# Expert layers: the first product with the weights as stationary operand

## The edit

The expert's first weights are copied to one of two fixed tiles per row tile (by ScalarE in glu and top1, by VectorE in top2) and become the stationary operand, in chunks of 128 columns; the transposed rows are the moving one. The inner layer then stands transposed in PSUM. ScalarE takes it out with bias and ReLU, one instruction per chunk, or VectorE multiplies by the gate, into one of three tiles. The inner transposes, their copies and VectorE's bias addition go. The bias is loaded as columns.

```diff
@@ -367,6 +367,7 @@
 FIRST_GROUP = tuple(t // ROUTED for t in STARTS)
 GROUPS_ROUTED = TILES // ROUTED
 RING = 8
+UC = UP // P
 
 
 def expert_block(nc, core, name, w_up, w_down, gate_w, gate_b, b_up=None, b_down=None, top=2, capacity=None, guard=False, room=None, late=None):
@@ -386,7 +387,8 @@
         gb = st.sb("gate_b", [P, E])
         wu = st.sb("w_up", [P, E * UP])
         wd = st.sb("w_down", [P, E * HC * D])
-        bu, bd = (None, None) if gated else (st.sb("b_up", [P, E * UP]), st.sb("b_down", [P, E * D]))
+        bu, bd = (None, None) if gated else (st.sb("b_up", [P, E * UC]), st.sb("b_down", [P, E * D]))
+        w_here = [st.sb(f"w_up_here{s}", [P, UP]) for s in range(2)]
         y_all = room if room else [st.sb("y", [P, TILES, D])]
         each_holds = TILES // len(y_all)
 
@@ -423,8 +425,7 @@
         g = [st.sb(f"rows{k}", [P, 2, D]) for k in range(2)]
         g_t = [st.sb(f"rows_t{s}", [P, P]) for s in range(2)]
         silu = [st.sb(f"silu{s}", [P, HC * P]) for s in range(2)] if gated else None
-        hid = [st.sb(f"hidden{s}", [P, HC * P]) for s in range(2)]
-        hid_t = [st.sb(f"hidden_t{s}", [P, HC * P]) for s in range(2)]
+        hid = [st.sb(f"hidden{s}", [P, HC * P]) for s in range(3)]
         o = [st.sb(f"out{k}", [P, 2, D]) for k in range(2)]
         back = st.sb("rows_back", [P, RING, top, D])
         if guard:
@@ -433,10 +434,10 @@
 
         ps_g = [st.ps(f"ps_rows{s}", [P, 512]) for s in range(2)]
         ps_u = [st.ps(f"ps_up{s}", [P, 512]) for s in range(2)]
-        ps_h = [st.ps(f"ps_hidden{s}", [P, 512]) for s in range(2)]
+        ps_t = [st.ps(f"ps_y_t{s}", [P, 512]) for s in range(2)]
         ps_o = [st.ps(f"ps_out{s}", [P, 512]) for s in range(2)]
 
-        ps_l, ps_t, (ps_place, ps_count) = ps_u, ps_h, ps_o
+        ps_l, (ps_place, ps_count) = ps_u, ps_o
 
         gate_loaded, weights, numbers, upto_set, upto_ready, own = [st.sem(n) for n in (
             "gate_loaded", "expert_weights_loaded", "numbers_ready", "minus_behind_set", "minus_behind_ready", "vector_steps")]
@@ -446,13 +447,13 @@
         sent = [st.sem(f"part_sent{p}") for p in range(len(PARTS))]
         g_loaded = [st.sem(f"rows_loaded{k}") for k in range(2)]
         stored = [st.sem(f"out_stored{k}") for k in range(2)]
-        g_t_ps, g_t_ready, up_done, silu_ready, hid_ready, hid_t_ps, hid_t_ready, down_done, o_ready = [
-            st.sem(n) for n in ("rows_transposed", "rows_t_ready", "up_done", "silu_ready", "hidden_ready",
-                                "hidden_transposed", "hidden_t_ready", "down_done", "out_ready")]
+        g_t_ps, g_t_ready, w_ready, up_done, silu_ready, hid_ready, down_done, o_ready = [
+            st.sem(n) for n in ("rows_transposed", "rows_t_ready", "w_up_ready", "up_done", "silu_ready", "hidden_ready", "down_done", "out_ready")]
         got = [st.sem(f"rows_back{r}") for r in range(RING)]
         first_added, added, guard_step, passed, passed_v = [st.sem(n) for n in (
             "first_rows_added", "rows_added", "guard_steps", "pool_passed", "vector_passed")]
         weight_loads = 2 if gated else 4
+        act_copies = gated or guard
 
         def experts_at(eng, i):
             _, e = nc.values_load_multi_w_load_instructions(
@@ -469,7 +470,8 @@
                 sp.dma_start(wd[:].rearrange("p (e c f) -> p e c f", e=E, c=HC),
                              w_down.rearrange("e (c p) f -> p e c f", p=P)).then_inc(weights, 16)
                 if not gated:
-                    sp.dma_start(bu[:], b_up.rearrange("(a e) f -> a (e f)", a=1).to_broadcast([P, E * UP])).then_inc(weights, 16)
+                    with nc.allow_non_contiguous_dma("bias columns"):
+                        sp.dma_start(bu[:].rearrange("p (e c) -> p e c", e=E), b_up.rearrange("e (c p) -> p e c", p=P)).then_inc(weights, 16)
                     sp.dma_start(bd[:], b_down.rearrange("(a e) f -> a (e f)", a=1).to_broadcast([P, E * D])).then_inc(weights, 16)
 
                 def load(m):
@@ -568,24 +570,19 @@
 
                 def up(n):
                     pe.wait_ge(g_t_ready, n + 1)
+                    pe.wait_ge(w_ready, n + 1)
                     if n >= 2:
                         pe.wait_ge(hid_ready, n - 1)
-                    nc.tensor.matmul(ps_u[n % 2][:], g_t[n % 2][:], wu[:, bass.ds(expert[n] * UP, UP)], start=True, stop=True).then_inc(up_done, 1)
-
-                def hidden_transposed(n):
+                    for c in range(UC):
+                        last = nc.tensor.matmul(ps_u[n % 2][:, c * P:(c + 1) * P], w_here[n % 2][:, c * P:(c + 1) * P], g_t[n % 2][:], start=True, stop=True)
+                    last.then_inc(up_done, 1)
+
+                def down(n):
                     pe.wait_ge(hid_ready, n + 1)
-                    if n >= 2:
-                        pe.wait_ge(hid_t_ready, n - 1)
-                    for c in range(HC):
-                        last = nc.tensor.transpose(ps_h[n % 2][:, c * P:(c + 1) * P], hid[n % 2][:, c * P:(c + 1) * P], core.ident[:])
-                    last.then_inc(hid_t_ps, 1)
-
-                def down(n):
-                    pe.wait_ge(hid_t_ready, n + 1)
                     if n >= 2:
                         pe.wait_ge(o_ready, n - 1)
                     for c in range(HC):
-                        last = nc.tensor.matmul(ps_o[n % 2][:, 0:D], hid_t[n % 2][:, c * P:(c + 1) * P],
+                        last = nc.tensor.matmul(ps_o[n % 2][:, 0:D], hid[n % 3][:, c * P:(c + 1) * P],
                                                 wd[:, bass.ds(expert[n] * (HC * D) + c * D, D)], start=c == 0, stop=c == HC - 1)
                     last.then_inc(down_done, 1)
 
@@ -608,7 +605,6 @@
                         transpose_rows(n + 2)
                     if n + 1 < QT:
                         up(n + 1)
-                    hidden_transposed(n)
                     if n >= 1:
                         down(n - 1)
                 down(QT - 1)
@@ -634,18 +630,24 @@
                         act.wait_ge(up_done, n - 1)
                     nc.scalar.copy(g_t[n % 2][:], ps_g[n % 2][:, 0:P]).then_inc(g_t_ready, 1)
 
+                def copy_w(n):
+                    if n >= 2:
+                        act.wait_ge(up_done, n - 1)
+                    nc.scalar.copy(w_here[n % 2][:], wu[:, bass.ds(expert[n] * UP, UP)]).then_inc(w_ready, 1)
+
                 def gate(n):
+                    act.wait_ge(up_done, n + 1)
                     if gated:
-                        act.wait_ge(up_done, n + 1)
                         if n >= 2:
                             act.wait_ge(hid_ready, n - 1)
                         nc.scalar.activation(silu[n % 2][:], ps_u[n % 2][:, 0:HC * P], ACT.Silu).then_inc(silu_ready, 1)
-
-                def keep_hidden_t(n):
-                    act.wait_ge(hid_t_ps, n + 1)
-                    if n >= 2:
-                        act.wait_ge(down_done, n - 1)
-                    nc.scalar.activation(hid_t[n % 2][:], ps_h[n % 2][:, 0:HC * P], ACT.Copy if gated else ACT.Relu).then_inc(hid_t_ready, 1)
+                    else:
+                        if n >= 3:
+                            act.wait_ge(down_done, n - 2)
+                        for c in range(UC):
+                            last = nc.scalar.activation(hid[n % 3][:, c * P:(c + 1) * P], ps_u[n % 2][:, c * P:(c + 1) * P], ACT.Relu,
+                                                        bias=bu[:, bass.ds(expert[n] * UC + c, 1)])
+                        last.then_inc(hid_ready, 1)
 
                 for n in range(FIRST_GROUP[2]):
                     keep_y_t(n)
@@ -654,15 +656,24 @@
                     keep_y_t(n)
                 exp_of(1)
                 exp_of(2)
+                act.wait_ge(weights, 16 * weight_loads)
+                act.wait_ge(table_ready, 3)
+                expert = experts_at(act, 0)
+                if act_copies:
+                    copy_w(0)
+                    copy_w(1)
                 rows_out(0)
                 rows_out(1)
                 gate(0)
                 for n in range(QT):
+                    if n % TURNS == 2 and n + 2 < QT:
+                        expert.update(experts_at(act, n + 2))
                     if n + 2 < QT:
                         rows_out(n + 2)
+                        if act_copies:
+                            copy_w(n + 2)
                     if n + 1 < QT:
                         gate(n + 1)
-                    keep_hidden_t(n)
 
             @block.vector
             def _(dve):
@@ -751,15 +762,16 @@
                     mine.step(v.tensor_scalar(expert_of[:, Q0[p]:Q0[p] + q], tile_expert[:, 0:q], 1.0, None, ALU.subtract))
                     v.engine_nop().then_inc(table_ready, 1)
 
+                def copy_w(n):
+                    if n >= 2:
+                        dve.wait_ge(up_done, n - 1)
+                    v.tensor_copy(w_here[n % 2][:], wu[:, bass.ds(expert[n] * UP, UP)]).then_inc(w_ready, 1)
+
                 def hidden(n):
```

(22 more changed lines are left out.)

## The computation

```python
# L0 ("glu"): 16 experts, the best 2 per row, inner width 256
hidden = silu(x @ w1[e]) * (x @ w2[e]);  y = hidden @ w3[e]
# L1 ("top1"): 8 experts, the best 1 with a capacity, inner width 512
y = relu(x @ w1[e] + b1[e]) @ w2[e] + b2[e]
# L2 ("top2"): 8 experts, the best 2 per row, inner width 512
y = relu(x @ W1[e].T + b1[e]) @ W2[e].T + b2[e]
# each y is weighted with the softmax over the chosen scores and added up per row
```

## Where the time went without the edit

| what | value |
|---|---|
| time, median of 3 runs | 3783.92 us (3782.9 to 3785.41) |
| profiled execution, its own time | 3793.14 us |
| span of its profile | 3791.6 us |
| TensorE busy (matmul / weight load) | 2850.5 us (75%) / 2195.2 us (58%) |
| VectorE / ScalarE / GpSimd busy | 2155.4 / 1201.8 / 938.3 us |
| first product on TensorE, glu and top1 + top2 | 183.3 us x352 and 250.4 us x480 |
| inner transposes on TensorE, top1 + top2 | 145.8 us x960 |
| VectorE's first bias addition, top1 + top2 | 165.4 us x240 |

### One profiled run, no edit

The page is one execution under the profiler, slowest core; times in us unless marked ns, Lnnn a source line. Parts: engine busy times, 40 slices in busy tenths (PEclk is TensorE's granted clock), DMA queues, the critical chain, the costliest instruction groups (busy, mean ns, idle before and its releaser), DMA issues. The chain is left out here.

```text
span 3791.6 us, 59579 instructions
## 1 busy us (share of the span) xinstructions
PE 2850.5 (75%) x16402; PEld 2195.2 (58%) x16402; DVE 2155.4 (57%) x7303; ACT 1201.8 (32%) x3245; POOL 938.3 (25%) x917
## 2 busy tenths in 40 slices
PE   2854999163798489999997489983540999868877
PEld 1753666153676467777775467762430676437777
DVE  3665355335567857777667535554447776226633
ACT  1521555010232323332222133333641333223433
POOL 0107644300532200000000474254312443012200
PEclk9976999576699779999999599996765898988789
DMA  5121443101324122223320333231100111000034
GB/s 186 50 89 62 123 112 107 50 0 44 123 82 107 26 100 97 99 96 113 106 90 31 102 103 89 73 83 48 36 22 8 58 64 56 26 14 0 0 95 130
DMA packets 235706, 275.06 MB, mean 73 GB/s; under 512 B 33624, under 2 KB 185692, under 8 KB 235228
## 3 DMA queue, kind: packets, MB, share of 16 engines
q1 hardware_dynamic: 213724, 226.18, 19.0%
q0 software_dynamic: 21760, 46.18, 4.0%
HBM read 187.32 MB, written 81.27 MB: 71 GB/s over the span
## 5 line engine op out<-in xcount | busy, mean ns | idle before, releaser
L1451 PE MATMUL _scan_ps_reset_candidate<-x,ident 128*128 128x256 f32 x1024 | 358.2, 434 | 0.0
L524 POOL DMA_INDIRECT top_rows_back<-sorted_out,top_slot x192 | 184.8, 963 | 322.4 <-DMA sorted_out<-top_out 213.8
L762 DVE TENSOR_TENSOR top_hidden<-top_ps_up,top_b_up 128x512 f32<-128x512 f32 x240 | 165.4, 689 | 167.9 <-PE top_ps_up L573 161.9
L502 POOL IOTA top_expert_number_int<- 128x8 int32 x2 | 0.3, 137 | 1043.6 <-POOLq L84 1043.6
L588 PE MATMUL top_ps_out<-top_w_down,top_hidden_t 128*128 x1920 | 254.2, 276 | 0.0
L573 PE MATMUL top_ps_up<-top_w_up,top_rows_t 128*128 x480 | 250.4, 604 | 0.5 <-ACT top_rows_t L635 0.2
L588 PEld LDWEIGHTS top_ps_out<-top_w_down,top_hidden_t 128*128 128x128 f32 x1920 | 234.1, 192 | 0.1
L648 ACT ACTIVATE top_hidden_t<-top_ps_hidden 128x512 f32<-128x512 f32 x240 | 143.4, 597 | 259.4 <-PE top_ps_hidden L580 259.4
L580 PEld LDWEIGHTS top_ps_hidden<-ident,top_hidden 128*128 128x128 f32 x960 | 119.3, 141 | 136.9 <-issue 109.5
L573 PE MATMUL glu_ps_up<-glu_w_up,glu_rows_t 128*128 x352 | 183.3, 603 | 0.2 <-ACT glu_rows_t L635 0.2
L1556 ACT ACTIVATE recur_scan_reset<-_scan_ps_reset_candidate,recur_scan_bias 128x32 f32<-128x32 f32 x256 | 73.5, 287 | 322.6 <-PE _scan_ps_reset_candidate L1451 322.6
(11 more groups left out here) (466 smaller groups left out, 7313.0 us busy)
## 6 DMA issues: line engine op xcount, KB each, us to landing
recur_adj_adj<-adj_band_scaled SPq DMA_DIRECT2D x32, 896.0 KB, 4.5
slice_weights<-make_sw SPq DMA_DIRECT2D x32, 512.0 KB, 2.6
spread_sw<-slice_weights SPq DMA_DIRECT2D x32, 512.0 KB, 3.6
recur_scan_push_adj<-in_push_adj SPq DMA_DIRECT2D x62, 256.0 KB, 2.8
top_rows<-sorted_in SPq DMA_DIRECT2D x120, 128.0 KB
sorted_out<-top_out SPq DMA_DIRECT2D x120, 128.0 KB, 2.3
recur_adj_adj<-in_far_adj SPq DMA_DIRECT2D x28, 512.0 KB, 4.2
sorted_in<-table_zeros SPq DMA_DIRECT2D x20, 576.0 KB
```

Source lines behind the costliest of these rows:

```text
L524: nc.gpsimd.indirect_dma_start(back[:, t % RING, k, :], None, core.sorted_out[0:(Q0[p] + Q[p]) * P, :], bass.IndirectOffsetOnAxis(ap=slot[ ...
L762: v.tensor_tensor(hid[n % 2][:], ps_u[n % 2][:], bu[:, bass.ds(expert[n] * UP, UP)], ALU.add).then_inc(hid_ready, 1)
L1451: return nc.tensor.matmul(out, lhs, rhs, start=start, stop=stop, skip_group_check=True)
```

## Expected

The prediction took the matrix engine to bound top2's loop, with ScalarE level in top1 and gathers limiting part of glu. Gains of 62 + 31 + 20 - 8 = 105 us gave 3680 us, 3645 to 3725 eight times in ten.

## Timing with the edit

New time over old: 0.9715, so faster.

The changed kernel takes 3671.47 us (median of four runs, 3667.74 to 3708.3) against 3784.66 us: a ratio of 0.9715 with a 95% interval of 0.9689 to 0.9742, 113 us less. Its profiled execution has a span of 3671.1 us, 120.5 less than the span before; 115 of these lie in the three loops over row tiles.

| loop (row tiles) | before, us | after, us | difference | forecast |
|---|---|---|---|---|
| glu (176) | 359.3 to 658.4 = 299.1 | 361.0 to 644.2 = 283.2 | -15.9 | -20 |
| top1 (88) | 1014.3 to 1240.1 = 225.8 | 998.8 to 1186.2 = 187.4 | -38.4 | -31 |
| top2 (152) | 2190.4 to 2542.3 = 351.9 | 2131.4 to 2422.3 = 290.9 | -61.0 | -62 |
| all outside the loops | 2914.8 | 2909.6 | -5.2 | +8 |

A forecast was written before the change was run, and what follows sets the result against it.

The forecast's parts named there:

- The matrix engine bounds the second top-k layer, and a tile falls from 2.30 to 1.89 us: Top2 loop, 152 tiles: matrix engine sets the pace without holes; 0.41 us less per tile, 62 us in all.
- The step from two wide to eight narrow passes: First product in top2: eight narrow passes should cost 0.89 us, like the second product's eight, against 0.86 for two wide.
- The first top-k layer gains 31 us: Top1 loop, 88 tiles: 0.35 us gained per tile, 31 us in all.
- the 0.35 us per tile: Top1: gain taken per tile, against 0.41 in top2, with ScalarE at 1.93 us level with the matrix engine.
- ScalarE would be level with the matrix engine there: Top1: four ReLUs and a row copy, 1.33 us, plus the weight copy, about 0.60, make 1.93 us per tile.
- The 0.265 us taken for a ReLU: ScalarE in top2 and top1: four 128-wide ReLUs and a row copy priced at 5 x 0.265 = 1.33 us.
- The gated layer gains 20 us, as gathers hold 72 of its 176 tiles: Glu loop: tiles fall from 1.63 to 1.44 us, but about 72 stay at 1.6 or above; 104 x 0.19 = 20 us.
- Copies at the starts, reads of expert numbers and bias columns cost 8 us: Added work at the three loop starts, expert-number reads and bias columns: some 8 us lost.
- The way to slower, ScalarE's work and its waits one after the other at 2.8 us per tile: ScalarE serial, matrix engine idle: 2.8 us per tile in top1, 2.4 in top2; about 3845 us; slower given 0.08.
- The 2.4 us that this way gave a tile of the second top-k layer: Top2 in the slower case: ScalarE's ReLUs, copies and product waits in series take 2.4 us per tile, costing 152 x 0.1.
- the sum, 105 us: Whole kernel: 62 in top2, 31 in top1 and 20 in glu, less 8 for starts, reads and bias columns.

## Afterwards

### Why the prediction was right, and where it was not

The main cause is settled: in the loops over row tiles TensorE, the matrix engine, sets the pace (a steady tile is passes end to end, and in the second top-k layer it was busy 351.9 of 351.9 us before and 290.3 of 290.9 after), and the change takes the inner transposes off it, 0.44 us per tile of the two layers of inner width 512 and 0.22 in the gated one. With the transposes put back alone, and all else of the change kept, the kernel took 3784.11 us, level with before (ratio 0.9999); with the transposes alone left out of the kernel before it took 3688.03 us, 97 of the 113 us.

Point by point:

- *The matrix engine bounds the second top-k layer, and a tile falls from 2.30 to 1.89 us.* Held: 1.89 measured at the same granted clock of 1.00, and 61.0 us in that loop where 62 were forecast. The step from two wide to eight narrow passes was priced from the second product's eight (0.89) and came out so.
- *The first top-k layer gains 31 us.* Too small: 38.4. The step that failed is the 0.35 us per tile. It gave back 0.06 us for ScalarE, which did not come: a steady tile went from 2.30 to 1.90 us, which alone makes 88 x 0.40 = 35 us. And it took 2.30 as the pace of all 88 tiles before, though VectorE held this layer back too: in the stretches that also carry the guarded addition of earlier results, the second product started late in 13 tiles, by 7.6 us in all, since the inner transposes waited for VectorE's bias addition. The matrix engine's waits for it before (us in total, times, longest), and one of them:

```profile
PE top_ps_hidden L580 <- DVE top_hidden L762: 5.5, 12, 0.7
```

```profile
1159.08 0.66 PE L580 MATMUL top_ps_hidden<-ident,top_hidden 128*128 128x128 f32 x4 [0.42 <-DVE top_hidden L762]
```

The weight loads of these transposes waited longer, but a weight load overlaps the pass before it, and only the 5.5 us above were waits of the passes:

```profile
PEld top_ps_hidden L580 <- DVE top_hidden L762: 26.3, 34, 1.4
```

With the transposes put back into the changed kernel and VectorE's addition still gone, this loop was 4.7 us shorter than before. So a small part of this layer's gain is VectorE's relief, a term that the sum did not have. At the new pace the relief is worth more: with the addition put back alone the loop was 20.9 us longer. Against the gain, the stop for sorted rows in mid-loop grew from 10.91 to 13.44 us.

- *ScalarE would be level with the matrix engine there.* It is: in a steady tile it copies rows and weights and runs four ReLUs in the 1.90 us that the tile takes, without a wait, and does not lengthen it, as these rows of the changed kernel show:

```profile
1061.06 1.14 ACT L648 ACTIVATE top_hidden<-top_ps_up,top_b_up 128x128 f32<-128x128 f32 x4
...
1061.76 1.06 PE L577 MATMUL top_ps_up<-top_rows_t,top_w_up_here 128*128 128x128 f32 x8
...
1062.08 0.28 ACT L631 COPY top_rows_t<-top_ps_rows 128x128 f32<-128x128 f32 x1
1062.22 0.66 ACT L636 COPY top_w_up_here<-top_w_up 128x512 f32 x1
...
1062.95 1.14 ACT L648 ACTIVATE top_hidden<-top_ps_up,top_b_up 128x128 f32<-128x128 f32 x4
```

The 0.265 us taken for a ReLU was too little for one alone (0.369), but four in a row take 1.14 us, since they overlap, so the sum was near. The Trainium skill, ScalarE: Activation LUTs, section "What ACT_TABLE_LOAD costs", says that a bias by pointer adds about 93 ns to an activation, and that activations back to back overlap by about 93 ns; here it is 369 - 265 = 104 ns between the ReLU with bias and the copy, and (4 x 369 - 1140) / 3 = 112 ns of overlap.
- *The gated layer gains 20 us, as gathers hold 72 of its 176 tiles.* The mechanism was right and the size a little off: 15.9. An undisturbed tile takes 1.45 us, as forecast (1.44), and VectorE waited 32.4 us for gathered rows. With one gathered token tile per two row tiles in place of two per three that wait was 2.2 us and the loop 11.5 us shorter. The term that the sum left out is the loads of sorted rows, which stand in the rest of the gap to 176 x 0.19 = 33 us: the matrix engine waited for them 1.6 us before and 11.1 after the change, and still 9.7 with the slower plan; no run took these waits alone away. By the code a load is issued three tiles ahead, which is less time when tiles are shorter. The waits before and after:

```profile
PE glu_ps_rows L567 <- DMA glu_rows<-sorted_in: 1.6, 4, 0.6
```

```profile
PE glu_ps_rows L569 <- DMA glu_rows<-sorted_in: 11.1, 18, 2.1
```

- *Copies at the starts, reads of expert numbers and bias columns cost 8 us.* Not seen: outside the loops the span is 5.2 us shorter. The loop of the second top-k layer starts with a wait for the first sorted rows, before and after:

```profile
2189.50 0.69 PE L567 MATMUL top_ps_rows<-ident,top_rows 128*128 128x128 f32 x2 [36.17 <-DMA top_rows<-sorted_in]
```

```profile
2130.57 0.69 PE L569 MATMUL top_ps_rows<-ident,top_rows 128*128 128x128 f32 x2 [36.34 <-DMA top_rows<-sorted_in]
```

The wait ends on a DMA, and is as long as before; the added first steps of ScalarE and VectorE fit beside it. The other two loops start with such a wait too, 30.76 us before and 29.27 after in the gated layer, 10.09 and 10.15 in the first top-k layer. The 5.2 us themselves are not from the change as far as the runs show: the stretch from the end of the first top-k loop to the start of the second, mostly the recurrent layer, took 950.3 us before, 945.2 after, 937.8 with the transposes put back and 951.8 with VectorE's addition put back.

- *The way to slower, ScalarE's work and its waits one after the other at 2.8 us per tile.* It did not come: in the rows above the first product of the next tile runs from 1061.76 while ScalarE empties the last one, from 1061.06 for 1.14 us, as two PSUM tiles and two weight tiles allow. The 2.4 us that this way gave a tile of the second top-k layer is not the sum of its own terms, 1.33 + 0.89 = 2.22, which lies under the 2.30 of before.

So the sum, 105 us against 113, was close partly by luck. The first top-k layer gave 7 us more than forecast and the gated one 4 less, the 8 us for the starts did not come, and the stretch between the two top-k loops differs by 14 us between runs, more than the miss of the whole sum.

### What to carry to other kernels

Where the matrix engine runs without holes, count its passes: a product whose result must be transposed next can be computed transposed by swapping its operands, at nearly the same cost for the product (0.89 us against 0.86 here) and none for the transposes. Here it also takes a copy of the weights per tile, 0.62 us on ScalarE or 0.42 on VectorE, beside the matrix engine. Before adding up such a gain, work out each other engine's turn per tile at the new, shorter pace, in the tiles that carry the most side work; here VectorE, with its addition kept beside the new work, would have held back 31 of 113 us, and the gathers held back 11. What is planned per tile (gathered rows, loads some tiles ahead) becomes tighter when tiles get shorter, and wants a new plan.

### What the runs showed of the hardware

At a granted clock of 1.00 a pass cost by its moving columns here: four times 128 columns in a pair of passes took 0.89 us, and 512 in a pair 0.86. A transpose of 128x128 float32 values costs 0.11 us in a row of them, half of a product of that size, though its record lasts 275 ns. The Trainium skill, TensorE: Matmul & The Clock Gate, "Part 4: PE-mode transpose", gives about 275 ns in a kernel for a transpose (of bf16); the traces agree for the record, but a transpose more or less per tile moved the time by 0.44 / 4 = 0.11 us only.
